# A blockwise triangular inverse on compact 32x32 blocks, with the transpose built beside it, in a gated delta-rule attention kernel

## The chip, the cores and the metric

One Trainium2 chip, all eight cores, one launch. Each core computes 512 of the 4096 output tokens (two sequences, four tiles of 512 tokens each) and runs the same program. To need nothing from another core, a core goes through all the tokens ahead of its own tile as well: every core handles four tiles, the last of which is its own. The metric is the time on the device, in microseconds, of the slowest core.

## The reference, cut to what matters

```
x = x + 0.5 * ffn(layernorm(x))            # binarized 512x512 weight
x = x + attention(layernorm(x))            # 16 heads, DK = DV = 128
x = x + 0.5 * ffn(layernorm(x))

# attention, for each head:
q, k, v = silu(causal_conv4(x @ W.T))
beta, amp = two small MLPs of (l2, l1, cosine) of k @ Wsv.T - v
g = -exp(A_log) * softplus(k/|k| * amp + dt_bias)      # a decay per key channel
for each token t:
    S  = S * exp(g_t)[:, None]
    S  = S + k_t (x) ((v_t - k_t @ S) * b_t)           # delta rule
    o_t = q_t @ S / sqrt(DK)
o = rms_norm(o) * norm_w * sigmoid(gate);  out = o @ Wo.T
```

The loop over tokens is computed in chunks of 128 tokens. Within a chunk the delta rule is a unit-triangular system. The kernel inverts its 128x128 matrix N explicitly and then gets a chunk's updates with one matmul. All data is float32.

## The kernel before, in words

The core's attention is a pipeline over slots. A slot advances six stages at once, each on another tile of tokens: `project`, `mix`, `scores`, `inverse`, `chunks`, `finish` (a stage is one slot behind the one ahead of it). There are 16 heads x 4 tiles = 64 slots and a tail of five. A body of 16 slots is written out; it runs first, then three times in a hardware loop, then comes the tail. In `head_body` each engine has its own list of calls for a slot, in an order written out by hand, and the engines meet through semaphores (`need(engine, signal, count)`). Each engine works strictly in its order.

A tile is four chunks (`u` = 0 to 3) of 128 tokens. Two stages matter here.

- `scores` works up seven levels l = 0 to 6. At level l, `products(j, l)` on PE (L795) computes, for each pair of neighbouring blocks of 2^l tokens, the products of the left block's keys with the right block's decayed keys, into the PSUM bank `prods` (for the core's own tile also with the queries, `kinds` = 2). `pick(j, l)` on DVE (L1402) puts them at their places in the SBUF tile `lq` with a predicated copy over 128x256 (own tile: 128x512), and `scale_up(j, l)` on DVE (L1421 to L1426) multiplies keys and decays up to the next block size.
- `inverse`, one slot later, builds N from these. `start_inverse` on POOL (L615) fills N with identities, and `invert(j, 0)` on DVE (L1441) puts in the lowest level. For each l from 1 to 6: `turn_t(j, l-1)` on PE (L837) transposes N with four 128x128 matmuls, `take_t` on ACT (L1138) copies half of it to T, `level_x` on PE (L811) multiplies the scores by T, `take_x` on ACT (L1131) copies that to `xl`, `correct` on PE (L826) multiplies by N, and `invert(j, l)` on DVE puts the result into N with a predicated copy. Levels 0 to 4 stay within 32x32 diagonal blocks; their matmuls contract over all 128 partitions and write 32 output partitions each.

`chunks` then runs the recurrence, chunk by chunk: `read_state` (PE, L865), `right_side` (DVE, L1453), `solve` with N (PE, L877), `take_w` (ACT, L1154), `write_state` (PE, L886), `new_state` (DVE, L1465). A float32 matmul shows as two records in the trace, a transpose as one.

## Time and profile before

| | |
|---|---|
| time before, median of 3 runs | 2717.07 us (2680.21 to 2727.51) |
| the profiled execution | 2692.53 us |
| its span, slowest core (core 3) | 2690.8 us |
| spans of the eight cores | 2662.1 to 2690.8 us |
| mean granted TensorE clock, cores 0 to 7 | 0.930, 0.919, 0.901, 0.899, 0.894, 0.894, 0.929, 0.925 |
| DVE busy | 2095.0 us (78%) |
| ACT busy | 1566.9 us (58%) |
| POOL busy | 723.2 us (27%) |

The profile is of one execution, on core 3. PE is TensorE's matmuls, PEld its weight loads, DVE VectorE, ACT ScalarE, POOL GpSimd. L795 is a line of the kernel before. Busy time is what the instructions of an engine covered; a row of the view in order of time gives the start, the length, the engine and line, the operation, its operands and how many records it merges, and in brackets how long the engine had been idle and what released it. The granted clock is a share of full speed.

### The profile page before, as it was taken

The page shows a single profiled execution, that of the slowest core. Times are in us where ns is not written, and L with a number is a line of the kernel's source. Part 1 is how long each engine was busy: PE and PEld are TensorE (multiplying, and loading weights), DVE is VectorE, ACT ScalarE, POOL GpSimd, SP SyncE. Part 2 cuts the span into 40 slices and gives each one's busy share as a digit, 9 for nine tenths or more (in the row PEclk, how much of TensorE's full clock was granted, in tenths as well). Part 3 has the DMA queues.
Part 4 walks back from the last instruction along what each step waited for, and adds up shares of the span by engine and source line. Part 5 has one row for each costly group of instructions (what it writes and reads, how often), then busy time and mean ns, then how long its engine had stood idle before and what let it go on. Part 6 is the DMA issues. An engine that isn't in the chain of part 4 may idle for free. (4 is left out here: it accounts for less than half of the span.)

```text
span 2690.8 us, 100025 instructions; the slowest of 8 cores (2662.1 to 2690.8 us)
## 1 busy us (share of the span) xinstructions
PE 2193.9 (82%) x40968; PEld 1526.3 (57%) x40968; DVE 2095.0 (78%) x5394; ACT 1566.9 (58%) x4759; POOL 723.2 (27%) x891
## 2 busy tenths in 40 slices
PE   4857887888888887878788888978788787888788
PEld 2435665656666565656566566656556565556553
DVE  5657888787787879888787878788788878888733
ACT  2255666566655666666656666566566666666511
POOL 1023332322222323232223323232133322333200
PEclk9978899999778999999779987799899999999799
DMA  3000000000000000000000000000000000000100
GB/s 122 12 1 14 3 15 3 15 3 2 15 2 15 2 16 3 15 2 3 16 3 15 2 15 3 15 3 3 16 2 15 3 15 3 15 3 3 67 2 36
DMA packets 16298, 34.88 MB, mean 13 GB/s; under 512 B 2528, under 2 KB 5472, under 8 KB 15456
## 3 DMA queue, kind: packets, MB, share of 16 engines
q1 hardware_dynamic: 15552, 27.10, 3.2%
q8 instruction: 332, 5.44, 0.8%
q10 hardware_dynamic: 288, 1.31, 0.1%
q14 instruction: 126, 1.03, 0.1%
HBM read 26.05 MB, written 2.36 MB: 11 GB/s over the span
## 5 line engine op out<-in xcount | busy, mean ns | idle before, releaser
L717 PE MATMUL h_ps_wide<-yT,wqkv 128*128 128x512 f32 x1152 | 586.5, 640 | 8.3 <-PEq L83 3.5
L1138 ACT COPY h_T<-h_ps_turn 128x256 f32<-128x256 f32 x384 | 142.7, 372 | 357.5 <-PE h_ps_turn L837 357.1
L1421 DVE TENSOR_TENSOR h_keys<-h_keys,h_decay_up 128x512 f32<-128x512 f32 x384 | 303.0, 789 | 36.3 <-PE h_ps_prods L795 32.7
L795 PE MATMUL h_ps_prods<-h_keys 128*32 128x16 f32 (+1 forms) x11776 | 244.2, 196 | 92.6 <-DVE h_keys L1424 34.6
L717 PEld LDWEIGHTS h_ps_wide<-yT,wqkv 128*128 128x128 f32 x1152 | 210.7, 201 | 186.8 <-issue 183.0
L837 PE MATMUL h_ps_turn<-ident,h_N 128*128 128x128 f32 x1536 | 274.4, 307 | 44.6 <-DVE h_N L1441 44.5
L1402 DVE COPY_PREDICATED lq<-mask,h_ps_prods 128x256 f32<-128x256 uint32 (+1 forms) x448 | 274.8, 613 | 5.0 <-PE h_ps_prods L795 4.9
L795 PEld LDWEIGHTS h_ps_prods<-h_keys 128*32 128x32 f32 x11776 | 195.8, 116 | 142.2 <-issue 68.7
L1131 ACT COPY xl<-h_ps_bt 128x256 f32<-128x256 f32 x384 | 143.7, 374 | 206.1 <-PE h_ps_bt L811 201.3
L837 PEld LDWEIGHTS h_ps_turn<-ident,h_N 128*128 128x128 f32 x1536 | 193.9, 155 | 101.3 <-DVE h_N L1441 65.0
L676 POOL TENSOR_TENSOR h_del<-h_u,h_del 128x512 f32<-128x512 f32 x64 | 81.6, 1275 | 620.9 <-DVE h_del L1372 620.9
L811 PEld LDWEIGHTS h_ps_bt<-h_T,lq 128*32 128x32 f32 x9728 | 158.1, 118 | 153.7 <-issue 106.0
L811 PE MATMUL h_ps_bt<-h_T,lq 128*32 128x16 f32 x9728 | 194.7, 193 | 56.3 <-issue 33.0
L1441 DVE COPY_PREDICATED h_N<-mask,h_ps_bt 128x256 f32<-128x256 uint32 x384 | 185.0, 482 | 66.2 <-PE h_ps_bt L826 62.8
L865 PE MATMUL h_ps_chain<-h_S,h_keys 128*128 128x128 f32 x480 | 121.4, 338 | 115.5 <-DVE h_S L1465 110.1
L658 POOL TENSOR_TENSOR h_hid<-h_feat,w 128x256 f32<-128x256 f32 x192 | 139.4, 726 | 277.5 <-DVE h_feat L1312 267.5
L826 PE MATMUL h_ps_bt<-h_N,xl 128*32 128x16 f32 x9728 | 192.7, 192 | 18.8 <-ACT xl L1131 11.9
L826 PEld LDWEIGHTS h_ps_bt<-h_N,xl 128*32 128x32 f32 x9728 | 151.1, 117 | 89.3 <-ACT xl L1131 53.4
L639 POOL TENSOR_TENSOR h_sq_kk<-h_keys 128x512 f32<-128x512 f32 x64 | 72.3, 1129 | 399.2 <-ACT h_keys L1019 399.2
L865 PEld LDWEIGHTS h_ps_chain<-h_S,h_keys 128*128 128x128 f32 x480 | 84.4, 208 | 165.7 <-DVE h_S L1465 126.4
L1266 DVE SCALAR_TENSOR_TENSOR h_v<-h_raw,h_convw,h_v 128x512 f32<-128x512 f32 x192 | 161.8, 843 | 10.1 <-ACT h_v L1011 6.9
L1010 ACT COPY h_raw<-h_ps_wide 128x512 f32<-128x512 f32 x144 | 84.8, 589 | 124.6 <-PE h_ps_wide L717 122.2
(207 smaller groups left out, 4921.8 us busy)
## 6 DMA issues: line engine op xcount, KB each, us to landing
wqkv<-in_wq SPq DMA_DIRECT2D x17, 256.0 KB, 2.8
wqkv<-in_wk SPq DMA_DIRECT2D x17, 256.0 KB, 3.4
wqkv<-in_wv SPq DMA_DIRECT2D x17, 256.0 KB, 3.7
yT<-in_wo SPq DMA_DIRECT2D x1, 4096.0 KB, 16.1
f_x<-in_x SPq DMA_DIRECT2D x3, 1024.0 KB, 9.2
ffn_w<-in_ffn_w SPq DMA_DIRECT2D x1, 1024.0 KB, 5.2
bwT_kept<-bwT SPq DMA_DIRECT2D x1, 1024.0 KB, 4.1
x<-in_x SPq DMA_DIRECT2D x1, 1024.0 KB, 14.1
```

Of the source, the lines that this page charges most:

```text
L717: mm = pe.matmul(out[:, :], M["wqkv"][:, n % 2, x, t * P:(t + 1) * P], M["yT"][:, t, i * TT:(i + 1) * TT], start=(t == 0), stop=(t == sh.k ...
L795: mm = pe.matmul(out[rows, 0:nq, first:first + n, :], M["k"][:, i % 4, u * P + rows.start:u * P + rows.stop], right[:, :, u * per + first: ...
L811: mm = pe.matmul(out[right, first:first + n, :], scores("inverse", j)[:, 0, u * P + right.start:u * P + right.stop], pairs(M["T"][:, :], l ...
L826: mm = pe.matmul(out[left, first:first + n, :], M["xl"][:, u * P + left.start:u * P + left.stop], pairs(M["N"][:, i % 2, :], l)[:, u * per ...
L837: mm = pe.transpose(PS["turn"][:, u * P:(u + 1) * P], M["N"][:, i % 2, u * P:(u + 1) * P], M["ident"][:, :])
L865: mm = pe.matmul(PS["chain"][:, 0:P], keys("chunks", j)[:, 0, u * P:(u + 1) * P], M["S"][:, u % 2, :], start=True, stop=True)
L1131: act.copy(pairs(M["xl"][:, :], l)[:, :, 0, :], flat(PS["bt"][:, 0:256], l)).then_inc(Sm["bt_out"], 1)
L1138: act.copy(pairs(M["T"][:, :], l + 1)[:, :, 0, :], pairs(PS["turn"][:, :], l + 1)[:, :, 0, :]).then_inc(Sm["t_out"], 1)
L1266: dve.scalar_tensor_tensor(taps(i, x), M["raw"][:, x, t:t + TT], M["convw"][:, x * TAPS + t:x * TAPS + t + 1], taps(i, x), ALU.mult, ALU.a ...
L1402: dve.copy_predicated(out, left_of_pair(l, nq * NU), src).then_inc(Sm["picked"], 1)
L1421: dve.tensor_tensor(kk, kk, both_decays(dl, l), ALU.mult).then_inc(Sm["scaled"], 1)
L1441: dve.copy_predicated(out, left_of_pair(l, NU), src).then_inc(Sm["inv"], 1)
```

## The change

N is no longer kept as a full matrix while it grows. Levels 0 to 4 work on compact 32x32 diagonal blocks: a bank `acc` holds, in 128 columns each, the blocks of N and of its transpose for the four chunks. They begin as identities and each level is added into them by the matmuls themselves (`start=False`), for N and for the transpose, so that no transposes and no predicated copies into N are left. The matmuls of these levels contract over 32 partitions and write 32 partitions. `take_n` on ACT copies both (128x256) to SBUF (`NT`). `spread_blocks` then puts the blocks at their places in a bank `inv` with matmuls by columns of the identity. Level 5 works on 32x32 blocks, level 6 on 64x64 blocks; N is copied out of `inv` by ACT (`take_n(j, 5)`: two copies; `take_n(j, 6)`: one, at the end of ACT's list). `pick` on DVE writes compact scores: 128x64 predicated at levels 0 to 4, plain copies of 128x128 and 64x256 at levels 5 and 6; for the own tile a second, predicated copy of 128x256 takes the queries' products. Memsets at the start blank the banks and tiles once. On PE `begin_inverse` stands where `turn_t(j, 0)` stood, `spread_blocks` where `turn_t(j, 4)` stood, `grow` where `correct` stood; the other `turn_t` are gone. The diff's core:

```diff
-            def start_inverse(j):
-
-                if not runs("inverse", j):
-                    return
-
-                need(pool, wps, wps.upto(j - 1))
-                pool.tensor_copy(M["N"][:, tile("inverse", j) % 2, :].rearrange("p (u c) -> p u c", c=P),
-                                 M["ident"][:, :].unsqueeze(1).broadcast_to([P, NU, P])).then_inc(Sm["n_reset"], 1)
...
-                    need(pe, picked, picked.at(j, l))
-                per = 64 >> l
+                    need(pe, scaled, scaled.at(j, nq * l))
+                    need(pe, picked, picked.at(j, nq * l))
...
                 for u in range(NU):
...
-                    for rows, _, first, n in block_pairs(l):
-                        mm = pe.matmul(out[rows, 0:nq, first:first + n, :], M["k"][:, i % 4, u * P + rows.start:u * P + rows.stop],
+                    for rows, first, n in block_pairs(l):
+                        at_k, at_q = u * kept, TT // 2 + u * 64 + (first << l)
+                        out = bank[rows, at_k:at_k + kept]
+                        out = bass.AP(out.tensor, out.offset, [out.ap[0], [at_q - at_k, nq], [1 << l, n], [1, 1 << l]])
+                        mm = pe.matmul(out, M["k"][:, i % 4, u * P + rows.start:u * P + rows.stop],
                                        right[:, :, u * per + first:u * per + first + n, 1, :], start=True, stop=True)
                 mm.then_inc(Sm["prods"], 1)
...
+            def begin_inverse(j):
 
                 if not runs("inverse", j):
                     return
                 i = tile("inverse", j)
                 need(pe, picked, picked.upto(j - 1))
-                need(pe, t_out, t_out.at(j, l))
-                need(pe, bt_out, bt_out.at(j, l - 1))
-                per = 64 >> l
+                need(pe, n_out, n_out.upto(j - 1))
+                acc, eye, below = PS["acc"], M["eye"], near_block(i, 0)
+                for c in range(4):
+                    q = quarter(c)
+                    pe.matmul(acc[q, 0:256].rearrange("p (n h) -> p n h", h=32), eye[q, :], eye[q, :].unsqueeze(1).broadcast_to([32, 8, 32]),
+                              start=True, stop=False, skip_group_check=True)
+                for c in range(4):
+                    q = quarter(c)
+                    pe.matmul(acc[q, 0:128], eye[q, :], below[q, :], start=False, stop=False, skip_group_check=True)
                 for u in range(NU):
-                    out = flat(PS["bt"][:, u * 64:(u + 1) * 64], l)
-                    for left, right, first, n in block_pairs(l):
-                        mm = pe.matmul(out[right, first:first + n, :], scores("inverse", j)[:, 0, u * P + right.start:u * P + right.stop],
-                                       pairs(M["T"][:, :], l)[:, u * per + first:u * per + first + n, 0, :], start=True, stop=True)
-                mm.then_inc(Sm["bt"], 1)
-
-            def correct(j, l):
+                    for c in range(4):
+                        q = quarter(c)
+                        mm = pe.matmul(acc[q, 128 + u * 32:160 + u * 32], below[q, u * 32:u * 32 + 32], eye[q, :],
+                                       start=False, stop=True, skip_group_check=True)
+                mm.then_inc(Sm["grown"], 1)
...
+                need(pe, n_out, n_out.at(j, NEAR))
+                inv, acc = PS["inv"][:, :].rearrange("p (u c) -> p u c", c=P), PS["acc"][:, 256:512].rearrange("p (u c) -> p u c", c=64)
+                for c in range(4):
+                    q = quarter(c)
+                    pe.matmul(inv[q, :, 32 * c:32 * c + 32], M["ident"][:, q], M["NT"][:, 0, :].rearrange("p (u c) -> p u c", c=32), start=True, stop=True)
+                for c in range(2):
+                    q = quarter(c)
+                    pe.matmul(acc[q, :, 32 * c:32 * c + 32], M["ident"][:, q], M["NT"][:, 1, :].rearrange("p (u c) -> p u c", c=32),
+                              start=True, stop=True, skip_group_check=True)
...
+                need(pe, picked, picked.upto(j - 1))
+                inv = PS["inv"]
+                if l < NEAR:
+                    need(pe, n_out, n_out.at(j, l))
+                    for u in range(NU):
+                        for c in range(4):
+                            q, cols = quarter(c), slice(u * 32, u * 32 + 32)
+                            mm = pe.matmul(inv[q, u * P + 64:u * P + 96], near_block(i, l)[q, cols], M["NT"][q, 1, cols], start=True, stop=True)
+                elif l == NEAR:
+                    need(pe, n_out, n_out.at(j, NEAR))
+                    for u in range(NU):
+                        for c in (0, 2):
+                            cols = slice(u * 32, u * 32 + 32)
+                            mm = pe.matmul(inv[quarter(c + 1), u * P + 64:u * P + 96], M["mid_pairs"][quarter(c), i % 2, cols],
+                                           M["NT"][quarter(c), 1, cols], start=True, stop=True)
+                else:
+                    need(pe, n_out, n_out.at(j, NEAR + 2))
+                    for u in range(NU):
+                        cols = slice(u * 64, u * 64 + 64)
+                        mm = pe.matmul(inv[64:128, u * P:u * P + 64], M["far_pairs"][0:64, i % 2, cols], M["T64"][0:64, cols], start=True, stop=True)
+                mm.then_inc(Sm["x_ready"], 1)
...
+                need(pe, x_out, x_out.at(j, l))
+                inv, acc, xl, N, T = PS["inv"], PS["acc"], M["xl"], M["NT"][:, 0, :], M["NT"][:, 1, :]
+                if l < NEAR:
+                    for u in range(NU):
+                        for c in range(4):
+                            q, cols = quarter(c), slice(u * 32, u * 32 + 32)
+                            pe.matmul(acc[q, cols], xl[q, cols], N[q, cols], start=False, stop=True, skip_group_check=True)
+                    for u in range(NU):
+                        for c in range(4):
+                            q, cols = quarter(c), slice(u * 32, u * 32 + 32)
+                            mm = pe.matmul(acc[q, 128 + u * 32:160 + u * 32], N[q, cols], xl[q, cols], start=False, stop=True, skip_group_check=True)
+                elif l == NEAR:
+                    q0, q1, q2, q3 = (quarter(c) for c in range(4))
+                    pe.matmul(inv[:, :].rearrange("p (u c) -> p u c", c=P)[q3, :, 64:96], M["eye"][q3, :],
+                              M["zero"][q3, :].rearrange("p (u c) -> p u c", c=32), start=True, stop=True)
+                    for u in range(NU):
+                        cols = slice(u * 32, u * 32 + 32)
+                        pe.matmul(inv[q0, u * P + 32:u * P + 64], xl[q1, cols], N[q1, cols], start=True, stop=True)
+                        pe.matmul(inv[q2, u * P + 96:u * P + 128], xl[q3, cols], N[q3, cols], start=True, stop=True)
+                    for u in range(NU):
+                        cols = slice(u * 32, u * 32 + 32)
+                        mm = pe.matmul(acc[q1, 256 + u * 64:288 + u * 64], N[q1, cols], xl[q1, cols], start=True, stop=True, skip_group_check=True)
+                else:
+                    for u in range(NU):
+                        mm = pe.matmul(inv[0:64, u * P + 64:u * P + 128], xl[64:128, u * 64:u * 64 + 64],
+                                       M["N"][64:128, i % 2, u * P + 64:u * P + 128], start=True, stop=True)
+                mm.then_inc(Sm["grown"], 1)
...
                 project_q_carry(j)
                 project(j, XQ)
                 project(j, XK)
-                turn_t(j, 0)
+                begin_inverse(j)
                 out_products(j, 0)
                 products(j, 1)
                 level_x(j, 1)
@@ -935,52 +999,48 @@
...
-                correct(j, 1)
+                grow(j, 1)
                 products(j, 2)
-                turn_t(j, 1)
                 write_state(j, 0)
...
                 solve(j, 2)
                 products(j, 5)
-                turn_t(j, 4)
+                spread_blocks(j)
                 token_sums(j)
                 out_products(j, 5)
                 write_state(j, 2)
...
                 turn_k(j)
-                correct(j, 6)
...
+                need(act, x_ready, x_ready.at(j, l))
+                need(act, grown, grown.at(j, l))
+                inv = PS["inv"][:, :].rearrange("p (u c) -> p u c", c=P)
+                if l <= NEAR:
+                    act.copy(M["xl"][:, 0:128].rearrange("p (u c) -> p u c", c=32), inv[:, :, 64:96]).then_inc(Sm["x_out"], 1)
+                else:
+                    act.copy(M["xl"][64:128, :].rearrange("p (u c) -> p u c", c=64), inv[64:128, :, 0:64]).then_inc(Sm["x_out"], 1)
...
+                need(act, grown, grown.at(j, l + 1))
+                inv, N = PS["inv"][:, :].rearrange("p (u c) -> p u c", c=P), inverse_of(j)
+                if l < NEAR:
+                    need(act, x_ready, x_ready.at(j, l))
+                    act.copy(M["NT"][:, :, :], PS["acc"][:, 0:256].rearrange("p (two c) -> p two c", two=2)).then_inc(Sm["n_out"], 1)
+                elif l == NEAR:
+                    need(act, wps, wps.upto(j - 1))
+                    act.copy(M["T64"][0:64, :], PS["acc"][0:64, 256:512]).then_inc(Sm["n_out"], 1)
+                    act.copy(N[64:128, :, 64:128], inv[64:128, :, 64:128]).then_inc(Sm["n_out"], 1)
+                else:
+                    act.copy(N[0:64, :, :], inv[0:64, :, :]).then_inc(Sm["n_out"], 1)
...
                 need(dve, prods, prods.at(j, l + 1))
                 if l == 0:
-                    need(dve, bt, bt.upto(j - 1))
-                    need(dve, inv, inv.upto(j - 1))
+                    need(dve, x_ready, x_ready.upto(j - 1))
...
-                dve.copy_predicated(out, left_of_pair(l, nq * NU), src).then_inc(Sm["picked"], 1)
+                bank = PS["prods"]
+                if l < NEAR:
+                    out = near_block(i, l).rearrange("p (u n two h) -> p u n two h", u=NU, two=2, h=1 << l)[:, :, :, 1, :]
+                    src = bank[:, 0:64].rearrange("p (u n h) -> p u n h", u=NU, h=1 << l)
+                    dve.copy_predicated(out, near_left(l), src).then_inc(Sm["picked"], 1)
+                elif l == NEAR:
+                    dve.tensor_copy(M["mid_pairs"][:, i % 2, :], bank[:, 0:128]).then_inc(Sm["picked"], 1)
+                else:
+                    dve.tensor_copy(M["far_pairs"][0:64, i % 2, :], bank[0:64, 0:256]).then_inc(Sm["picked"], 1)
+                if nq == 2:
+                    out = M["seen"][:, :].rearrange("p (u n two h) -> p u n two h", u=NU, two=2, h=1 << l)[:, :, :, 1, :]
+                    src = bank[:, 256:512].rearrange("p (u n h) -> p u n h", u=NU, h=1 << l)
+                    dve.copy_predicated(out, left_of_pair(l, NU), src).then_inc(Sm["picked"], 1)
...
-                    need(dve, picked, picked.upto(j - 1))
-                    src = scores("inverse", j)[:, 0, :].rearrange("p (u n two h) -> p u n two h", u=NU, two=2, h=1)[:, :, :, 1, :]
-                else:
...
-                    src = PS["bt"][:, 256:512].rearrange("p (u n h) -> p u n h", u=NU, h=1 << l)
-                out = M["N"][:, i % 2, :].rearrange("p (u n two h) -> p u n two h", u=NU, two=2, h=1 << l)[:, :, :, 1, :]
-                dve.copy_predicated(out, left_of_pair(l, NU), src).then_inc(Sm["inv"], 1)
```

## Rows read from the trace of the kernel before

**Rows 1.** Page, parts 1 and 2: busy time per engine, and the granted clock
```profile
PE 2193.9 (82%) x40968; PEld 1526.3 (57%) x40968; DVE 2095.0 (78%) x5394; ACT 1566.9 (58%) x4759; POOL 723.2 (27%) x891
...
PEclk9978899999778999999779987799899999999799
```

**Rows 2.** POOL's reset of N (L615), one a slot: durations, first and last start
```profile
L615 POOL COPY h_N<-ident x64: 604/609/1161, 205.2 to 2586.5; 128x512 f32<-128x512 f32 x64
```

**Rows 3.** Five slots: stretch, length, busy PE, PEld, DVE, ACT, POOL, then clock, DMA
```profile
1001.55:1038.31 36.76, 29.73 (x624) 20.39 (x624) 31.98 (x88) 26.58 (x85) 13.41 (x14) 1.00 0.01 3
1038.31:1074.72 36.41, 28.12 (x598) 19.80 (x598) 33.77 (x84) 22.09 (x68) 10.67 (x15) 0.95 0.01 2
1074.72:1107.83 33.11, 27.97 (x608) 19.96 (x609) 29.98 (x77) 22.06 (x70) 11.09 (x14) 0.95 0.01 3
1107.83:1147.40 39.57, 34.50 (x702) 24.98 (x702) 29.61 (x78) 24.14 (x73) 11.16 (x14) 0.95 0.08 24
...
735.14:774.31 39.17, 33.01 (x601) 23.31 (x600) 34.24 (x84) 22.60 (x70) 10.54 (x14) 0.76 0.01 2
```

**Rows 4.** Who PE waited for: total us, times, longest
```profile
PE h_ps_chain L865 <- DVE h_S L1465: 110.1, 71, 2.7
...
PE h_ps_turn L837 <- DVE h_N L1441: 44.5, 69, 2.0
```

**Rows 5.** DVE groups by form: out<-in, shapes, count, busy us, mean ns
```profile
L1441 DVE COPY_PREDICATED h_N<-mask,h_ps_bt 128x256 f32<-128x256 uint32 x384 | 185.0, 482 | 66.2 <-PE h_ps_bt L826 62.8
L1402 DVE COPY_PREDICATED lq<-mask,h_ps_prods 128x256 f32<-128x256 uint32 x336 | 174.7, 520 | 0.4 <-PE h_ps_prods L795 0.4
...
L1402 DVE COPY_PREDICATED lq<-mask,h_ps_prods 128x512 f32<-128x512 uint32 x112 | 100.1, 894 | 4.5 <-PE h_ps_prods L795 4.5
...
L1441 DVE COPY_PREDICATED h_N<-mask,lq 128x256 f32<-128x256 uint32 x64 | 57.0, 890 | 1.1 <-POOL h_N L615 0.4 <-DVE h_neg_ah L1528 0.2
...
L1462 DVE COPY h_S<-h_ps_chain 128x128 f32<-128x128 f32 x16 | 4.5, 284 | 0.0
```

**Rows 6.** PE groups by form: the transposes of N
```profile
L837 PE MATMUL h_ps_turn<-ident,h_N 128*128 128x128 f32 x1536 | 274.4, 307 | 44.6 <-DVE h_N L1441 44.5
```

**Rows 7.** PE in order of time, two pairs: start, us, line, shapes, records
```profile
1040.82 0.46 PE L795 MATMUL h_ps_prods<-h_keys 128*32 128x32 f32 x32
1041.21 3.70 PE L717 MATMUL h_ps_wide<-yT,wqkv 128*128 128x512 f32 x8
...
1085.00 0.45 PE L826 MATMUL h_ps_bt<-h_N,xl 128*32 128x16 f32 x32
...
1085.28 0.46 PE L795 MATMUL h_ps_prods<-h_keys 128*32 128x16 f32 x32
```

**Rows 8.** ACT groups by form: copies out of PSUM
```profile
L1138 ACT COPY h_T<-h_ps_turn 128x256 f32<-128x256 f32 x384 | 142.7, 372 | 357.5 <-PE h_ps_turn L837 357.1
...
L1154 ACT COPY h_w<-h_ps_chain 128x128 f32<-128x128 f32 x256 | 67.8, 265 | 56.6 <-PE h_ps_chain L877 54.8
```

**Rows 9.** From correct(1) to level_x(2), in order of time
```profile
1085.64 0.71 DVE L1441 COPY_PREDICATED h_N<-mask,h_ps_bt 128x256 f32<-128x256 uint32 x1
...
1086.41 0.66 PE L837 MATMUL h_ps_turn<-ident,h_N 128*128 128x128 f32 x4 [0.67 <-DVE h_N L1441]
...
1088.09 0.45 PE L811 MATMUL h_ps_bt<-h_T,lq 128*32 128x16 f32 x32
```

**Rows 10.** Before read_state(2), the same slot
```profile
1095.22 0.63 ACT L1019 ACTIVATE h_v<-h_v 128x512 f32<-128x512 f32 x1 [2.33 <-DVE h_v L1266]
...
1095.50 0.49 PE L865 MATMUL h_ps_chain<-h_S,h_keys 128*128 128x128 f32 x2 [1.82 <-DVE h_S L1465]
```

**Rows 11.** Around turn_t(4), the same slot
```profile
1100.23 0.66 PE L837 MATMUL h_ps_turn<-ident,h_N 128*128 128x128 f32 x4
...
1101.15 0.35 ACT L1138 COPY h_T<-h_ps_turn 128x256 f32<-128x256 f32 x1
...
1101.72 0.49 PE L886 MATMUL h_ps_chain<-h_w,h_kT 128*128 128x128 f32 x2 [0.47 <-ACT h_w L1154]
```

More of the change, by code:

```diff
@@ L1208, in _ @@
                 take_w(j, 0)
-                take_t(j, 1)
+                take_n(j, 1)
                 take_x(j, 2)
@@ L1220, in _ @@
                 square_q(j)
-                take_t(j, 3)
+                take_n(j, 3)
                 normed(j)
@@ L1227, in _ @@
                 soft_exp(j)
-                take_t(j, 4)
+                take_n(j, 4)
                 take_w(j, 2)
@@ L1235, in _ @@
                 decays(j)
-                take_t(j, 5)
+                take_n(j, 5)
                 take_w(j, 3)
```

161 lines of the change are left out of this document (74 added, 87 removed).

## The prediction

> **What bounds the kernel now.** I read the page first. PE is busy for 82% of the span and DVE for 78% [rows 1]: two engines near their limit, so neither number alone says which decides. The granted clock is the second thing to see: 7 or 8 tenths in 13 of the 40 slices [rows 1], and there PE does the same work more slowly.
>
> The slot is the unit. POOL resets N once a slot, 64 times from 205.2 to 2586.5 us [rows 2], so a slot takes (2586.5 - 205.2)/63 = 37.8 us, and what a slot gains is gained 64 times. Four slots in a row at a high clock take 36.8, 36.4, 33.1 and 39.6 us [rows 3]. In the first three DVE is the busiest engine (32.0, 33.8, 30.0 us, against 29.7, 28.1 and 28.0 of PE); in the fourth, where the queries' projection is made too, PE is (34.5). ACT has 22 to 27 us of work. A slot is 1.08 to 1.15 times as long as the work of its busiest engine. In the low-clock slot PE has 33.0 us instead of 28.1 [rows 3], and DVE is no longer alone.
>
> Last, the waits of PE: 110.1 us for `new_state` on DVE and 44.5 us for `invert` [rows 4]. In the order of time these are instructions that stand behind other DVE work: PE sits idle for 1.82 us before `read_state(2)`, and ACT for 2.33 us in the same moment, both for DVE [rows 10]. So DVE's queue sets the pace of most slots, with PE close behind.
>
> **The change part by part.**
>
> **DVE, removed.** `invert` goes at all levels: 185.0 + 57.0 = 242 us [rows 5]. `pick` shrinks. From 520 ns at 256 elements and 894 ns at 512 [rows 5] an element costs 1.46 ns over a fixed 0.15 us, so 64 elements cost 0.24 us (bounds: 0.15, and 0.52 if size didn't count). Levels 5 and 6 become plain copies: 0.28 us at 128 elements [rows 5], and some 0.42 at 256 by ACT's ratio for the same two sizes, 372/265 [rows 8]. In the 48 slots without queries that saves 5 x 0.28 + 0.24 + 0.10 = 1.74 us each, 84 us in all. In the 16 with queries the second copy (0.52) eats most of it: 5 x 0.13 + 0.09 - 0.05 = 0.7 us, 11 us in all. Sum: 242 + 95 = 337 us, 5.3 us a slot (4.5 in the own tile's; 3.8 on average if the small copies were no cheaper).
>
> **PE, removed.** Six transposes of N a slot: 274.4 us [rows 6], 4.3 us a slot.
>
> **PE, added.** A group of 16 small matmuls is 32 records and is followed by the next group of its kind after 0.28 us: 8.75 ns a record, with four column groups at work at once [rows 7]. With 32 columns the next work, full-width, follows after 0.39 us [rows 7]; I take 0.11 of that for the change of form. A full-width record of 512 columns takes 3.70/8 = 0.46 us, 0.9 ns a column [rows 7]. So: `grow(1)` to `grow(4)` have 32 matmuls for 16, +0.3 us each, 1.2. `begin_inverse`: 4 matmuls of 256 columns and 4 of 128, four at once, 2 x 0.23 + 0.23, and 16 small ones, 0.3: 1.0. `spread_blocks`: 0.23 for the first four, 0.23 for the other two: 0.5. `grow(5)`: a matmul of 128 columns by zeros and four more that share one column group: 0.5. Groups of another form now stand side by side (`products` with `level_x` and `grow`) three times more a slot: 0.3. Sum 3.5 us against 4.3 taken away: PE gains 0.8 us a slot by this, and I take 0.5, since part of the 4.3 is fill that its neighbours had hidden. The trace has no matmul that contracts over 32 partitions. The bounds of its price are 8.75 ns a record (the four at once of the column groups) and 35 ns (one at a time: four times that).
>
> The rule that speaks against this part is in the Trainium skill, "TensorEngine Tiling (Array Packing)", Restrictions and Gotchas: tiles of different row groups can't access the same PSUM bank at once, and here all four write bank `acc` (each into its own 32 partitions). Its page "TensorE: Matmul & The Clock Gate", Part 3, reports that row and column tiles compose, with a bank of its own for each row. By the first rule the added work would be priced at the upper bound, which is the slow rival below; no row here shows which holds.
>
> **The chain of a level.** Before, a level ran `correct`, `invert` on DVE, `turn_t`, `take_t`, `level_x`. After `correct(1)` (1085.00 to 1085.45) came a DVE copy of 0.71 us, a PE wait of 0.67, a transpose of 0.66, and `level_x(2)` at 1088.09 [rows 7, 9]. DVE and the transpose now drop out, and `take_n` can start right behind `grow`. At each of levels 1 to 6 that takes away a wait of PE for DVE, 44.5 us in all [rows 4], 0.7 us a slot. It is within what I take below, not on top of it.
>
> **ACT.** Copies of 128x256 take 0.37 us and of 128x128 0.27 [rows 8], 0.8 ns an element over 0.16. `take_t` was 6 x 0.37 = 2.2; `take_n` is 5 x 0.37, two of 256 elements, and one of 512 elements (0.59): 3.2. `take_x` goes from 6 x 0.37 to 5 x 0.27 + 0.37 = 1.7. Net +0.4 us a slot on an engine with 22 to 27 us of work in 33 to 40 [rows 3]: mostly hidden. `take_n(j, 6)` closes ACT's list and waits for PE's last group of the slot; behind it stands the next slot's `take_raw`, which waits for 3.7 us of projection anyway [rows 7]. Without this cover it would cost its 0.6 us.
>
> **The new wait.** `spread_blocks` stands where `turn_t(4)` stood but needs `take_n(4)`. `turn_t(4)` began at 1100.23, while ACT's copy ended at 1101.50 [rows 11]: PE would stand 1.3 us, and behind it are `token_sums` and `write_state(2)`. The latter already waited 0.47 us for ACT until 1101.72 [rows 11]; it would now start some 0.7 us later. Bounds 0 (what follows waits for ACT anyway, or DVE's earlier work brings ACT forward) and 0.7 us a slot; I take 0.3.
>
> **POOL and the start.** The reset of N leaves POOL's queue (0.67 us a slot, waiting for `solve(3)`), and `hidden` behind it waits for DVE's features in any case: nothing. The waits of `pick(0)` change names, from `invert(6)`'s to `grow(6)`'s, one slot before. The memsets run once: under 3 us.
>
> **The sum.** Not 337 us: once DVE is 5 us lighter, PE is the busiest engine. I take the new busiest engine of each shown slot: PE 29.2, DVE 29.3, PE 27.5, PE 34.0. I multiply by 1.14, near the top of today's ratios, because two more engines stand close behind and PE's waits for ACT stay. That gives 33.3, 33.4, 31.3 and 38.8 us: 136.8 against 145.9, or 2.3 us a slot. The new wait takes 0.3: 2.0. For the low-clock slots I take half of 2.3 less 0.3, since PE's work grows to 33 us and more: 0.9. With 13 slices of 40 low that is 0.67 x 2.0 + 0.33 x 0.9 = 1.64 us a slot, 105 us in 64: 2692.5 - 105 = 2588 us against the profiled execution. The median of the three runs is 0.9% above that execution, by which it would be 2611. The three runs lie on both sides of the profiled one, so I stay with its sum: **2590 us**.
>
> **The rivals.**
>
> *All of DVE's relief counts.* For: the first three slots follow DVE at 1.08 to 1.15, and PE's largest wait is for DVE [rows 3, 4]. Against: PE has 28 to 34 us of its own. If slots came down to 1.08 times the new busiest engine: 31.5 + 31.6 + 29.7 + 36.7 = 129.5 us, 4.1 a slot, 262 in all: 2430 us. Chance 0.15.
>
> *ACT takes DVE's place.* `spread_blocks` waits its whole 0.7 us and ACT's 0.4 us lies on the path, since the later half of a slot is paced by ACT's copies and sums. For: PE waits for ACT's copy in rows 11. Against: ACT is idle for 2.33 us in rows 10, waiting for DVE. 1.1 of the 2.0 us go: 0.5 to 0.9 a slot is left, 2635 to 2660 us, and up to 2685 by the median. Chance 0.2.
>
> *Slower: the row groups take turns.* The change puts 24 + 64 + 128 = 216 matmuls a slot, 432 records, on 32-partition tiles that write one bank. At 35 ns instead of 8.75 they cost 432 x 26 ns = 11.3 us a slot: PE has some 40 us, a slot over 42, +5 us: about 3010 us. It decides from some 12 to 13 ns a record: 432 x 4 ns is 1.7 us and eats the gain. Against: four column groups do overlap today [rows 7], and here the four tiles differ in both. Chance 0.11.
>
> *The change doesn't relieve DVE as said:* small copies cost as much as large ones. Then 95 us of DVE's relief are missing, a quarter, about 30 us of time: 2615. It is inside the forecast's own range.
>
> **How the numbers follow.** Forecast 2590, own range 2510 to 2640, chance 0.54; rivals 0.15, 0.2, 0.11. What can be told from no change is about 2%, 2663 to 2771 us. Below 2663: 0.54 + 0.15 + half of the ACT case, 0.78; I keep 0.74, as the forecast's upper tail and a slot that simply stays as long belong to no change: 0.15. Slower: 0.11. The range 2450 to 2690 leaves out most of the slow rival and half of the full-relief one, 0.2 in all.
>
> **What would show it.** `invert` and the transposes are gone; DVE is busy for some 1760 us, PE for about the same share of a shorter span or more. Small copies near 0.24 us. `grow(1)` to `grow(4)` as 64 records in about 0.75 us: if they take over 1 us, the row groups don't overlap. PE's wait for `new_state` clearly below 110 us; a new wait of `spread_blocks` for ACT's copy, about 1 us long, in most slots. The slots between queries' projections near 33 us. The prediction is wrong if PE's busy time rises by more than 100 us, or if ACT becomes what PE waits for in several places a slot.

## The result, and the profile after

The changed kernel takes 2785.64 us, the median of four runs (2763.56 to 2872.02), beside 2704.27 us for the kernel before in the same comparison (2680.21 to 2727.51). The ratio is 1.030, with a 95% interval of 1.017 to 1.044. A second measurement of the same changed kernel gave 1.026 [1.021, 1.030]. It is slower, by 1.7 to 4.4%; the forecast was 2590 us. In some executions of every kernel here the cores of a die run slower for long stretches, and the ratios leave those executions out. The profiled execution took 2783.31 us, and its cores 2742.7 to 2781.6.

The first two parts of the page after, on core 3, answer to [rows 1]. The first line is busy us, share of the span and instructions; the digits are tenths, one for each fortieth of the span:

```profile
PE 2381.7 (86%) x52104; PEld 1650.5 (59%) x52104; DVE 1723.8 (62%) x5060; ACT 1585.4 (57%) x4887; POOL 673.8 (24%) x837
...
PEclk9977867889788898778787788777897898777699
```

DVE lost 371 us of work, and PE's busy time grew by 188. The clock line has fallen: below 9 tenths in 32 of the 40 slices, where [rows 1] had 13. The mean over the eight cores went from 0.911 to 0.843.

These slices mix two things. Core 3 stands at a granted clock of 0.81 for 407 us before and 555 us after (between 200 and 2550 us). Cores 0, 1, 6 and 7 before and cores 0, 1 and 4 to 7 after have no such stretch. What moved on all cores is the time at the lower of TensorE's two levels (1.2 GHz, a granted clock of 0.5). I cut 200 to 2550 us into stretches of 1 us and count those with a mean clock below 0.6: core 0 has 286 us before and 631 us after. I call this the half-clock time below. The eight cores have 286 to 318 us before and 624 to 709 after.

Core 0, without any stretch at 0.81, gives the account. Its span grew by 78 us (2664.6 to 2742.7), PE's busy time by 173 us (2145.1 to 2318.1), and PE's idle time fell by 95 us. An estimate from these numbers: if PE was busy through the 345 us that came to the half-clock time, and work takes twice as long there, half of them, 172 us, is PE's busy time made longer by the clock. That is as much as it grew.

**The new instructions cost what was forecast.** In the order of time of core 3 after, one level of the inverse; the last column is the records merged in the row:

```profile
1118.02 0.49 PE L882 MATMUL h_ps_acc<-h_NT,h_xl 32*32 32x32 f32 x32
1118.32 0.48 PE L886 MATMUL h_ps_acc<-h_xl,h_NT 32*32 32x32 f32 x32
1118.73 0.48 PE L804 MATMUL h_ps_prods<-h_keys 128*32 128x16 f32 x32
...
1127.04 0.47 PE L838 MATMUL h_ps_inv<-h_NT,ident 128*32 128x128 f32 x8 [0.84 <-ACT h_NT L1204]
```

`grow` is L882 and L886, `spread_blocks` L838. The second group of `grow` starts 0.30 us behind the first, and the next full-height group 0.41 us behind that: 9.4 ns a record where [rows 7] had 8.75, and 0.71 us for `grow` where 0.75 was expected. The copies of `pick`, in the groups by form (count, busy us, mean ns of one, idle time before them):

```profile
L1477 DVE COPY_PREDICATED h_near_pairs<-near,h_ps_prods 128x64 f32<-128x64 uint32 x320 | 79.4, 248 | 10.0 <-PE h_ps_prods L804 8.5
...
L1481 DVE COPY h_far_pairs<-h_ps_prods 64x256 f32<-64x256 f32 x64 | 26.5, 415 | 17.0 <-PE h_ps_prods L804 16.7
L1479 DVE COPY h_mid_pairs<-h_ps_prods 128x128 f32<-128x128 f32 x64 | 18.1, 284 | 4.3 <-PE h_ps_prods L804 4.3
```

0.248, 0.415 and 0.284 us: the forecast had 0.24, 0.42 and 0.28.

**Where the clock falls.** First four slots in a row of core 0, cut at the slots' starts, before and then after (stretch, length, busy PE, PEld, DVE, ACT, POOL, then clock, DMA share and GB/s). The fourth makes the queries' projection too:

```profile
1143.68:1179.83 36.15, 28.36 (x615) 19.27 (x613) 31.46 (x87) 25.75 (x79) 12.22 (x14) 1.00 0.01 3
1179.83:1215.71 35.88, 27.54 (x608) 19.47 (x609) 34.14 (x85) 22.53 (x75) 10.71 (x14) 1.00 0.01 3
1215.71:1250.14 34.43, 29.32 (x610) 21.58 (x609) 30.01 (x78) 21.91 (x69) 10.86 (x13) 0.90 0.01 3
1250.14:1290.15 40.01, 35.12 (x707) 25.51 (x706) 29.57 (x77) 24.48 (x77) 10.13 (x11) 0.96 0.01 3
```

```profile
1173.13:1211.79 38.66, 33.53 (x787) 23.45 (x787) 25.35 (x79) 25.45 (x78) 11.20 (x13) 0.82 0.01 3
1211.79:1249.56 37.77, 32.27 (x783) 23.03 (x784) 29.51 (x85) 22.88 (x75) 9.81 (x12) 0.86 0.01 3
1249.56:1284.07 34.51, 30.14 (x785) 22.07 (x784) 24.10 (x71) 23.18 (x76) 10.58 (x12) 0.88 0.01 3
1284.07:1328.80 44.73, 40.99 (x879) 29.27 (x879) 23.66 (x70) 24.85 (x77) 10.51 (x11) 0.81 0.01 3
...
1719.20:1751.59 32.39, 27.08 (x784) 19.09 (x783) 23.40 (x70) 22.25 (x72) 10.55 (x12) 1.00 0.01 4
1751.59:1792.15 40.56, 34.95 (x881) 25.45 (x879) 22.73 (x70) 24.84 (x78) 10.62 (x13) 0.96 0.08 24
```

The last two rows are the key: at a clock of 1.00 and 0.96, PE is busy for 27.1 and 35.0 us in these two kinds of slot, about what it was before at 0.95 (28.0 and 34.5 in [rows 3]). In the four slots shown first of after it is 30 to 41 us, at 0.81 to 0.88. So it is the clock that made PE's busy time grow, and not more work.

The 60 slots of the four bodies give the size. On core 0 35 of them were above a clock of 0.93 before and 5 after, and the mean slot went from 37.4 to 38.7 us. Slots of one kind can be compared at a like clock. This table takes them from the cores without a stretch at 0.81; in brackets are the number of slots and their mean clock:

| kind of slot | before, us | after, us |
|---|---|---|
| first, 0.94 to 0.97 | 36.8 (11, 0.954) | 35.8 (3, 0.952) |
| first, 0.895 to 0.925 | 38.3 (18, 0.910) | 36.8 (4, 0.907) |
| second, 0.895 to 0.925 | 38.0 (22, 0.910) | 35.9 (34, 0.905) |
| third, 0.94 to 0.97 | 33.2 (42, 0.949) | 33.2 (6, 0.949) |
| third, 0.895 to 0.925 | 34.3 (18, 0.902) | 33.9 (24, 0.907) |
| fourth, 0.94 to 0.97 | 39.9 (37, 0.957) | 40.2 (2, 0.949) |
| fourth, 0.895 to 0.925 | 41.3 (12, 0.915) | 40.9 (2, 0.899) |
| fourth, 0.86 to 0.89 | 42.8 (11, 0.882) | 42.8 (4, 0.876) |

At a like clock the first kind is shorter by 1.1 to 1.5 us and the second by 2.1; the third and the fourth change by 0.4 us at most. That is about 0.9 us a slot (my estimate over the four kinds). PE's busy time is 0.3 us shorter in the first kind and 0.4 us longer in the third and fourth, in the rows from 0.94 to 0.97.

The fine cut over the end of one slot and the start of the next, with the same columns, on core 0, before and then after:

```profile
1242.00:1246.00 4.00, 2.52 (x70) 1.93 (x63) 3.87 (x14) 4.00 (x19) 2.88 (x3) 0.93 0.01 4
1246.00:1250.00 4.00, 3.83 (x26) 3.14 (x26) 3.83 (x9) 2.52 (x12) 0.92 (x3) 0.64 0.00 0
1250.00:1254.00 4.00, 3.65 (x56) 2.85 (x57) 1.99 (x11) 3.06 (x10) 0.10 (x1) 1.00 0.00 0
1254.00:1258.00 4.00, 4.00 (x11) 1.78 (x10) 0.45 (x1) 1.16 (x2) 3.61 (x6) 1.00 0.02 4
```

```profile
1280.00:1284.00 4.00, 3.24 (x24) 2.67 (x25) 3.38 (x9) 3.93 (x21) 0.97 (x2) 0.81 0.01 2
1284.00:1288.00 4.00, 4.00 (x53) 3.51 (x51) 1.48 (x9) 2.93 (x6) 0.64 (x2) 0.50 0.01 2
1288.00:1292.00 4.00, 4.00 (x8) 1.93 (x9) 0.00 (x0) 0.16 (x1) 3.39 (x5) 0.50 0.02 4
1292.00:1296.00 4.00, 4.00 (x10) 1.80 (x9) 0.50 (x1) 1.18 (x2) 0.00 (x0) 0.91 0.00 0
```

Before, the clock dips for a moment and is back to 1.00 when the next slot begins. After, it is 0.50 for 8 us from the slot's start, and the queries' projection, 16 records of 512 columns, begins in that hole. The same 16 records, in the order of time, before and after:

```profile
1253.13 7.11 PE L717 MATMUL h_ps_wide<-yT,wqkv 128*128 128x512 f32 x16 [0.24 <-ACT h_kT L1146]
```

```profile
1288.39 9.24 PE L723 MATMUL h_ps_wide<-yT,wqkv 128*128 128x512 f32 x16
```

This hole is the rule. In the first 8 us of the 15 slots of this kind in the bodies, the time at 0.5 is 0.0 to 0.2 us a slot before (the eight cores) and 6.0 to 7.3 after.

**The waits moved.** These are the waits of PE after; [rows 4] had 110.1 us for `new_state` and 44.5 for `invert`:

```profile
PE h_ps_inv L856 <- ACT h_NT L1204: 53.3, 114, 0.8
PE h_ps_chain L929 <- DVE h_S L1533: 50.6, 48, 1.7
PE h_ps_inv L838 <- ACT h_NT L1204: 46.7, 53, 1.7
PE h_ps_inv L900 <- ACT h_xl L1195: 16.2, 31, 0.9
PE h_ps_inv L868 <- ACT h_N L1208: 7.6, 15, 0.7
```

The two waits for DVE lost 104 us (59.5 and 44.5), and the four for ACT at the inverse's new places are 123.8 us. These are not all. Over all of PE's waits on this core those for DVE fell from 288 to 131 us and those for ACT rose from 110 to 188, and PE's idle time fell from 497 to 400 us (span less busy time). So PE did wait less, by 97 us, and lost more than that by its clock.

### The profile page after: what moved, and what is told of

It reads as the page before. It is cut to its first block and busy times, and to the rows that moved or that the text cites. A ratio compares the mean times of both kernels' runs of the same rounds, so it can differ in the third digit from the quotient of the medians.

```text
span 2781.6 us, 121254 instructions; the slowest of 8 cores (2742.7 to 2781.6 us)
## 1 busy us (share of the span) xinstructions
PE 2381.7 (86%) x52104; PEld 1650.5 (59%) x52104; DVE 1723.8 (62%) x5060; ACT 1585.4 (57%) x4887; POOL 673.8 (24%) x837
## 5 line engine op out<-in xcount | busy, mean ns | idle before, releaser
L723 PE MATMUL h_ps_wide<-yT,wqkv 128*128 128x512 f32 x1152 | 655.5, 705 | 7.9 <-PEq L84 5.5
L1204 ACT COPY h_NT<-h_ps_acc 128x256 f32<-128x256 f32 x320 | 117.5, 367 | 301.2 <-PE h_ps_acc L826 282.1
L1193 ACT COPY h_xl<-h_ps_inv 128x128 f32<-128x128 f32 x320 | 85.2, 266 | 278.5 <-PE h_ps_inv L856 212.3
L856 PEld LDWEIGHTS h_ps_inv<-h_NT,h_near_pairs 32*32 32x32 f32 x8192 | 100.3, 114 | 141.1 <-issue 83.7
L856 PE MATMUL h_ps_inv<-h_NT,h_near_pairs 32*32 32x32 f32 x8192 | 126.0, 201 | 62.0 <-ACT h_NT L1204 53.3
L1533 DVE SCALAR_TENSOR_TENSOR h_S<-h_S,h_chunk_decay,h_ps_chain 128x128 f32<-128x128 f32 x240 | 82.1, 342 | 121.4 <-PE h_ps_chain L950 80.8
L1339 DVE SCALAR_TENSOR_TENSOR h_keys<-h_raw,h_convw,h_keys 128x512 f32<-128x512 f32 x192 | 143.6, 748 | 18.6 <-ACT h_keys L1071 17.7
L950 PE MATMUL h_ps_chain<-h_w,h_kT 128*128 128x128 f32 x512 | 140.9, 362 | 2.8 <-ACT h_w L1226 2.5
L886 PE MATMUL h_ps_acc<-h_xl,h_NT 32*32 32x32 f32 x8192 | 129.7, 198 | 12.8 <-issue 12.6
L941 PE MATMUL h_ps_chain<-h_rhs,h_N 128*128 128x128 f32 x512 | 135.1, 350 | 3.8 <-DVE h_rhs L1521 1.7
```

Of the source, the lines that this page charges most:

```text
L723: mm = pe.matmul(out[:, :], M["wqkv"][:, n % 2, x, t * P:(t + 1) * P], M["yT"][:, t, i * TT:(i + 1) * TT], start=(t == 0), stop=(t == sh.k ...
L856: mm = pe.matmul(inv[q, u * P + 64:u * P + 96], near_block(i, l)[q, cols], M["NT"][q, 1, cols], start=True, stop=True)
L886: mm = pe.matmul(acc[q, 128 + u * 32:160 + u * 32], N[q, cols], xl[q, cols], start=False, stop=True, skip_group_check=True)
L941: pe.matmul(PS["chain"][:, P:2 * P], M["N"][:, i % 2, u * P:(u + 1) * P], M["rhs"][:, u % 2, :], start=True, stop=True).then_inc(Sm["wps"], 1)
L950: mm = pe.matmul(PS["chain"][:, 2 * P:3 * P], M["kT"][:, i % 2, u * P:(u + 1) * P], M["w"][:, u * P:(u + 1) * P], start=True, stop=True)
L1193: act.copy(M["xl"][:, 0:128].rearrange("p (u c) -> p u c", c=32), inv[:, :, 64:96]).then_inc(Sm["x_out"], 1)
```

## The experiments

"Heated" is a kernel with full-array matmuls added of which nothing is read. Ratios are to the kernel before, run beside each on the same chip, with 95% intervals. The mean clock is that of the eight cores in the profiled execution; stretches at 0.81 lower it too. The half-clock time is counted as above, for core 0 and as the range of the eight cores. Before and after it is much the same on cores with and without stretches at 0.81.

| kernel | ratio | mean clock | half-clock us, core 0 | eight cores |
|---|---|---|---|---|
| before | 1 | 0.911 | 286 | 286 to 318 |
| after | 1.030 [1.017, 1.044] | 0.843 | 631 | 624 to 709 |
| after again | 1.026 [1.021, 1.030] | 0.846 | 709 | 605 to 709 |
| 32 rows in before | 1.0055 [1.0013, 1.0097] | 0.902 | 370 | 351 to 374 |
| transposes back | none given | 0.894 | 388 | 388 to 491 |
| full matmuls added | 1.0195 [1.0155, 1.0235] | – | 318 | 251 to 318 |
| spread later | 1.021 [1.016, 1.026] | 0.851 | 616 | 589 to 680 |
| before, one transpose | 0.993 [0.988, 0.9985] | 0.873 | 443 | 426 to 490 |
| DVE load back | 1.035 [1.026, 1.044] | 0.847 | 649 | 649 to 723 |
| spread later, heated | 0.997 [0.992, 1.001] | 0.907 | 374 | 283 to 376 |
| heated only | 0.9935 [0.9835, 1.0035] | – | 326 | 280 to 364 |
| heated more | 1.006 [1.000, 1.012] | 0.925 | 291 | 276 to 338 |
| heated, swap | 0.996 [0.989, 1.0035] | 0.898 | 291 | 291 to 385 |
| before heated | none given | 0.895 | 324 | 260 to 332 |

In the profile of "full matmuls added" all cores stand at 0.81 for 1118 us or more, and in that of "heated only" six cores for 417 us or more, so their mean clock isn't compared. Every half-clock time rests on one profile.

**The 32-row form alone, in the kernel before.** `level_x` and `correct` contract over their own 32 partitions at levels 1 to 4; nothing else changes.

```
+ k = left if l < 5 else slice(0, P)
- ... scores("inverse", j)[:, 0, ...], pairs(M["T"][:, :], l)[:, ...]
+ ... scores("inverse", j)[k, 0, ...], pairs(M["T"][:, :], l)[k, ...]
```

> The kernel before, with one thing changed: the matmuls of levels 1 to 4 of the inverse contract over the 32 partitions of their own block instead of all 128 (the others hold zeros, so the result is the same). Same count of instructions, transposes and DVE copies kept. Theory A (the 32-partition matmuls use a quarter of the array and the granted clock falls for it): mean clock of the cores falls from about 0.91 by 0.03 or more, time 1.01 to 1.05 of before, the lost time in the slots with the queries' projection. Theory B (the clock fell because the transposes of N, full-array work, are gone): clock and time as before, within 1%. Theory C (row groups in one bank take turns): the groups of 32 records take longer than 0.45 us, time over 1.05.

Measured 2722.31 us, 1.0055. Its small matmuls of levels 1 to 4, by form (a group of `level_x` or `correct` is 32 records):

```profile
L812 PE MATMUL h_ps_bt<-h_T,lq 32*32 32x16 f32 x8192 | 123.0, 186 | 39.7 <-issue 20.9 <-DVE lq L1404 13.7 <-ACT h_T L1140 2.5
...
L828 PE MATMUL h_ps_bt<-h_N,xl 32*32 32x16 f32 x8192 | 115.9, 182 | 3.4 <-ACT xl L1133 0.5
```

Together they are busy for 238.9 us; at full height the same groups took 121.9 and 118.0, 239.9 in all. Had the row groups taken turns, these 256 records a slot would have cost 256 x 26 ns = 6.7 us more. The groups are busy as long as before, and still the half-clock time is 84 us longer on core 0, and longer on every core (351 to 374 us for 286 to 318). So with the same count and cost of matmuls the clock falls more when they use 32 rows.

**Transposes put back into the changed kernel.** Four transposes of a block of zeros at each of four places where `turn_t` stood, those of levels 1 to 4. The last one, `turn_t(5)` late in the slot, is not put back.

```
+ def warm(j):
+     for u in range(NU):
+         pe.transpose(PS["inv"][:, u*P:(u+1)*P], M["zero"][:, :], M["ident"][:, :])
```

> The kernel after, with four transposes of a tile of zeros into the unused places of bank inv, at four of the old places of turn_t (levels 1 to 4); nobody waits for them. Theory A: clock stays near 0.84, the 2 us a slot are added work, ratio to before 1.04 to 1.08. Theory B: clock back to about 0.91, ratio 0.98 to 1.02.

Measured 2804.82 us, the median of six runs (2757.18 to 2842.55), too scattered for a ratio. The half-clock time fell on core 0 from 631 to 388 us, which is the best of the eight cores (388 to 491), and the mean clock rose from 0.843 to 0.894. The profiled execution took 2757.18 us, 6 us less than the quickest run of after (2763.56), though PE did 16 transposes a slot more; another run took 2842.55. So the time says little; the clock says that the transposes matter to it. The hole at the start of the slots with the queries' projection stays: 5.1 to 7.1 us of the first 8.

**Full matmuls in the same places.**

```
+     for u in range(4):
+         pe.matmul(PS["inv"][:, u*P:(u+1)*P], M["wsv"][:, :], M["zero"][:, :], start=True, stop=True)
```

> The kernel after, with four 128x128x128 matmuls (weights times a tile of zeros, into the unused places of bank inv) at the same four places; nobody waits for them; 0.9 us of PE each, 3.5 us a slot. If the clock is what the change lost and full-array work holds it up (A and B alike), mean clock rises from 0.84 to 0.90 or more and the ratio to before stays at or below the 1.03 of the change in spite of 3.5 us more work. If the clock has nothing to do with the array's use, it stays at 0.84 and the ratio is 1.08 to 1.12.

Measured 2764.21 us, 1.0195. 16 matmuls a slot, some 3.5 us of PE's work, made the kernel no slower than after (1.026 again, 1.030). The half-clock time is 318 us on core 0, half of after's, but in a profiled execution of 2870.99 us, most of it at 0.81; I rest nothing on it alone.

**`spread_blocks` moved behind `token_sums` and `write_state(2)`.**

```
- spread_blocks(j)          # behind products(j, 5)
  token_sums(j); out_products(j, 5); write_state(j, 2)
+ spread_blocks(j)
```

> The kernel after, with spread_blocks moved behind token_sums and write_state(2), just ahead of level_x(5). If the new wait for ACT's copy (46.7 us in 53 waits in the profile of after) is what the change lost, the ratio to before falls from 1.03 to 1.01 or less. If the clock is the cause, the clock stays near 0.84 and the ratio between 1.015 and 1.035.

Measured 2769.01 us, 1.021, the same as after again (2768.72 us). PE's wait at `spread_blocks` (46.7 us) is gone, and `write_state` waits instead:

```profile
PE h_ps_chain L950 <- ACT h_w L1226: 30.7, 51, 1.2
```

Most of the wait only moved, and the time stayed. The new wait that I had priced at 0.3 us a slot can't be told in these runs.

**The kernel before with a quarter of its transposes of N.** `turn_t` turns one chunk's block of four; the rest of its bank is zeros, so the inverse of the other three chunks is not computed as it should be.

```
- for u in range(NU):
+ for u in range(1):      # in turn_t
```

> The kernel before with only the first of the four transposes in each turn_t, everything else as it was (the transposes of chunks 1 to 3 are left out, so their part of the inverse is not computed). PE has 2.4 us a slot less to do, 150 us in all, and no other instruction changes. If full-array transposes hold the granted clock up: half-clock time grows from about 270 us to 450 or more, mean clock falls below 0.89, and time stays within 2% of before or rises. If they don't: clock 0.91 and time 0.96 to 0.985 of before.

Measured 2677.97 us, 0.993. The transposes left are these, where [rows 6] had 274.4 us, and the page's first two parts:

```profile
L837 PE MATMUL h_ps_turn<-ident,h_N 128*128 128x128 f32 x384 | 131.3, 342 | 47.9 <-DVE h_N L1441 47.8
```

```profile
PE 2134.9 (80%) x39816; PEld 1446.9 (54%) x39816; DVE 2091.7 (78%) x5395; ACT 1557.6 (58%) x4759; POOL 729.8 (27%) x891
...
PEclk9977877888778887898888989988898888998799
```

143 us of transposes went, but PE's busy time fell by only 59 us, and the half-clock time rose from 286 to 443 us on core 0, and on every core (426 to 490 us for 286 to 318). The pages compare like cores: each stood at 0.81 for some 400 us (407 before, 388 here). This is a part of the change's mechanism in the kernel before, with no other part of it. It takes work away and puts none in its place, so it doesn't part full-array work from any work of PE; the 32-row form above does.

**DVE's load put back.** Seven copies of 128x192 into a place that nobody reads, through a slot.

```
+ def ballast(j, n):
+     dve.copy_predicated(M["dump"], mask[:, 0:3], mask[:, 3:6])
```

> The kernel after, with seven predicated copies (128x192, SBUF to an unread tile) put back into DVE's list where invert stood, 3 to 4 us a slot of DVE work. If the relief of DVE was worth something in this kernel, the time rises by 1.5% or more over after (ratio to before 1.045 and up). If DVE was no longer what a slot follows, it stays within 0.7% of after (1.02 to 1.037).

Measured 2795.04 us, 1.035, 26 us over after again; the intervals overlap, so the difference may be less, or some 60 us.

```profile
L1515 DVE COPY_PREDICATED h_dump<-mask 128x192 f32<-128x192 uint32 x448 | 191.5, 428 | 1.4 <-issue 0.7
```

191.5 us of DVE's work, half of what the change had taken away, cost some 26: in the changed kernel a slot no longer follows DVE closely.

**The changed kernel, heated, `spread_blocks` later.** Two full matmuls of which nothing is read, at each of three places late in the slot: ahead of `token_sums`, in `spread` for `bc_c`, and in `turn_k`.

```
+ for u in range(2):
+     pe.matmul(out[:, u*P:(u+1)*P], M["wsv"][:, :], M["wsv"][:, :], start=True, stop=True)
```

> The kernel after, with spread_blocks later and two unneeded 128x128x128 matmuls at each of three late places of a slot: ahead of token_sums, in spread(bc_c) and in turn_k; 1.3 us of PE work a slot. If the clock is the cause: half-clock time from 650 to 400 us or less, mean clock 0.88 or more, ratio to before 0.985 to 1.01, faster than after in spite of the added work. If not: slower than after by 2%, ratio 1.04 to 1.06.

Measured 2693.79 us, 0.997. The page's first two parts and one of the three added groups:

```profile
PE 2311.7 (86%) x52864; PEld 1627.4 (61%) x52864; DVE 1759.3 (66%) x5060; ACT 1584.7 (59%) x4887; POOL 686.0 (26%) x837
...
PEclk8977977899899987888889999989899989999799
```

```profile
L771 PE MATMUL h_ps_wide<-wsv 128*128 128x128 f32 x248 | 50.4, 336 | 17.8 <-ACT h_sq_hh L1105 17.8
```

760 records of work were added, and PE's busy time fell by 70 us; the mean clock is 0.907 and the half-clock time 374 us. The move alone was worth nothing above, so the added work makes the kernel 3% faster, and the next run tries it without the move. The hole at the slot's start is gone: 0.0 us at 0.5 in the first 8, on all cores.

**Heated, `spread_blocks` where the change has it.** The same six matmuls, and no move.

> The kernel after with the unneeded matmuls of e7 at the same three places (two ahead of spread_blocks, two in spread(bc_c), two in turn_k), but spread_blocks left where the change put it. It parts e7's gain of 2.9% over after into clock and order: if the clock made it, ratio to before 0.995 to 1.01 and half-clock time near 360 us; if the later spread_blocks made most of it, ratio 1.015 or more.

Measured 2722.91 us, 0.9935 [0.9835, 1.0035]; half-clock time 326 us, and 306 and 300 us on cores 6 and 7, which stood at 0.81 for only 146 us (after: 692 and 709). The whole interval lies below those of after and after again. So the heat does it without the move.

**More heat: four matmuls at each place for two.**

> e7 with four unneeded matmuls at each of the three places instead of two, 1.3 us more of PE a slot. If half clock can still be bought back, half-clock time falls below 300 us and the ratio stays at 0.99 to 1.00; if two were enough, 85 us of added work show: ratio 1.01 to 1.03.

Measured 2724.41 us, 1.006. The half-clock time is 276 to 338 us, about that of before, and the time is longer than with six matmuls (0.997), by intervals that still overlap: the second six seem to cost more than the clock still had to give.

**Heated, with `write_state(1)` ahead of `level_x(3)`.**

```
- level_x(j, 3); write_state(j, 1)
+ write_state(j, 1); level_x(j, 3)
```

> e7 with write_state(1) ahead of level_x(3) in PE's list, as ACT copies w before N there; level_x(3) then waits less for take_n(2) (62 us in 128 waits for all levels in e7). Ratio to before 0.985 to 0.995 if that wait was on the path; 0.995 to 1.005 if grow(3) waits for take_x(3) instead.

Measured 2723.44 us, 0.996 [0.989, 1.0035]: no difference to the heated ones.

**The kernel before, heated.** Two matmuls in `spread` for `bc_c` and two in `turn_k`.

> The kernel before with two unneeded matmuls in spread(bc_c) and two in turn_k, 0.9 us of PE a slot. Control: if more full-array work helps any version, ratio 0.985 to 0.995 and half-clock time below its 270 us; if the kernel before has no clock to win back, 1.00 to 1.02.

Measured 2793.8 us, the median of five scattered runs (2757.49 to 2862.09); no ratio. Its half-clock time is 260 to 332 us on the eight cores, beside 286 to 318 before. So the heat won back no clock to speak of, and the quickest of the five runs is slower than the quickest of the kernel before beside it (2692.93): here heat seems only to cost.

**The changed kernel, unchanged, once more**, as the point to compare with:

> The kernel after, unchanged, on the same chip as the three others, so that they can be compared with it directly: ratio to before 1.016 to 1.044 as before, half-clock time near 650 us.

Measured 2768.72 us (2767.07 to 2777.35), 1.026.

No complete kernel here beats the one before beyond its interval; "before, one transpose" (0.993) leaves work out. The two nearest are "heated only" (0.9935) and "spread later, heated" (0.997).

## Why the prediction was wrong

**The step that failed is in the sum**: slots of after were given the clock of the slots before, 0.67 of them high and 0.33 low. The term "- 105 us" stands on it. The runs show another split: on core 0 5 of 60 slots above 0.93 instead of 35, and 631 us of half-clock time instead of 286. No rival had the clock in it either. PE's waits did shrink, by 95 us on that core, and the clock made PE's busy time 173 us longer.

The price of a low clock was also read from a slot that has little to do with the edit. The low slot of [rows 3] (33.0 us of PE for 28.1) stood at 0.81 for 32.3 us and at 0.5 for 6.8 us, and most of the lowest slices of [rows 1] are such stretches. The half-clock time was 286 to 318 of 2350 us, some 13%, and not the 33% of the sum. That this share could move with the edit is what I never asked.

**What the runs show in its place.** The clock is the cause of the loss: with heat, and no other edit, the changed kernel is 3% faster (0.9935 for 1.026), and its half-clock time is about half. That less full-array work lowers the clock is shown on every core by the 32-row form (351 to 374 us for 286 to 318) and fits the missing transposes (426 to 490). That such work raises it is shown by the transposes put back (388 to 491 for 624 to 709) and by the heated kernels.

How much each part of the change adds is less sure. On core 0 the 32-row form alone cost 84 us of half-clock time, and three quarters of the transposes 157; together 241 of the 345 that the change cost. That sum takes the two to add up, and one profile of each stands behind it. And neither shows the hole at the start of the slots with the queries' projection, a large single piece (15 times 7.0 us on core 0, 105 of the 345): they have 0.0 to 0.2 and 0.2 to 1.0 us at 0.5 in the first 8, where the change has 6.0 to 7.3. The transposes put back at levels 1 to 4 leave it, and heat late in the slot closes it. That points to what stands late in the slot, where the change took `turn_t(5)` out and put levels 5 and 6 on blocks of 32 and 64 rows. It isn't shown: none of these was tried alone, and the hole may need several parts at once. DVE's relief is not the rest: with half of its load put back the half-clock time stayed at 649 us. `begin_inverse` and `spread_blocks` alone weren't tried.

The Trainium skill, "TensorE: Matmul & The Clock Gate", Part 4, says that a transpose doesn't count as busy for the clock as a matmul does. By that, taking the transposes away would have left the clock alone. The traces speak otherwise, by the 443 us for 286 and the 388 for 631 on core 0, and on the other cores alike.

**The second step: 1.14 times the busiest engine.** At a like clock a slot came out some 0.9 us shorter, where 2.0 was forecast for high clocks, and two of the four kinds gained next to nothing. Against PE's busy time, slots of after above 0.94 are 1.14 to 1.21 times as long (35.2 us in 40.2, 28.5 in 33.2, 29.6 in 35.8). PE was to have 0.5 us of work less a slot; at a like clock its busy time moved by -0.3 to +0.4 us. PE's waits for DVE fell by 157 us on core 3, and those for ACT rose by 78; the new ones stand at `level_x(1)` to `level_x(4)` (53.3) and at `spread_blocks` (46.7). The term "DVE relief" was right in its size (371 us, for 337) and small in its worth in the changed kernel: of 191 us put back the time felt some 26.

**What was right.** The prices of the small matmuls (9.4 ns a record for 8.75), of the small copies, of `grow` (0.71 us for 0.75), and DVE's busy time (1724 us for 1760). The wait of `spread_blocks` came, 53 times, up to 1.7 us long. Both written signs of being wrong came: more than 100 us on PE's busy time (188), and ACT as what PE waits for in several places a slot.

**The rivals.** The row groups don't take turns: four tiles in four row groups write their own parts of one bank, and a group of 32 records takes 0.30 us. So the slower rival had the sign right and the mechanism wrong. The rule of the Trainium skill, "TensorEngine Tiling (Array Packing)", Restrictions and Gotchas, that I named beside that rival isn't borne out for such tiles: by it a group would have taken over 1 us (32 records at the prediction's 35 ns, an estimate). "ACT takes DVE's place" is true in part: PE waits for ACT now, but moving one of the two largest of these waits changed nothing. "All of DVE's relief" is refuted by the slots at a like clock: at 0.94 and more they stay at 1.14 to 1.21 times PE's busy time, not 1.08. In the chances, 0.54, 0.15 and half of 0.2 make 0.79, not 0.78; nothing rests on it.

## What to carry to other kernels

On TensorE's clock an edit that removes full-array work, or splits it into small tiles, is not free even where the engine's work stays the same: count the share of the stretches at half clock before, and ask which instructions stood ahead of the ones where it fell. When PE's busy time rises with no more work in it, compare slots at the same granted clock before looking at waits. And ask which low clock it is: 0.81 and 0.5 can give the same digit on the page, and only the second moved on every core with this edit. A few full-array matmuls late in a stage bought the clock back here, and are worth measuring in two amounts, since twice as many gained nothing more.

## What the runs showed of the hardware

- Work added to the busiest engine can make a kernel faster: six matmuls a slot took the ratio from 1.026 to 0.9935; with `spread_blocks` moved too, PE's busy time on the slowest core went from 2381.7 to 2311.7 us.
- Work added late in one slot raises the clock at the start of the next. After, 6.0 to 7.3 of the first 8 us of the slots with the queries' projection are at 0.5, and with six full matmuls late in the slot before, none ("spread later, heated"). In the slot shown 16 records of the projection take 9.24 us for 7.11.
- The same matmuls on 32 rows instead of 128, as many and as long busy (238.9 us for 239.9), raise the half-clock time from 286 to 318 us to 351 to 374.
- Four 32x32 tiles, each in its own row group and column group and all in one PSUM bank, run at 9.4 ns a record.
- Three quarters of the transposes of N gone (143 us of PE's work) bought 0.7%, with half-clock time up from 286 to 443 us on core 0.
